# Moving the gate's Silu of the scan stage from the end of one unit to slot 8 of the next

### Which function is being tuned?

```python
xz = x @ in_proj_w.T
xi, z = jnp.split(xz, 2, axis=-1)
xc = _silu(conv_b + causal_conv(xi, conv_w))
dbl = xc @ x_proj_w.T
dt = jax.nn.softplus(dbl[..., :DT_RANK] @ dt_proj_w.T + dt_proj_b)
...
dA = jnp.exp(dt[..., None] * A)
h = dA_t * h + dBu_t          # over time, 16 states for each of 512 channels
y = ys.transpose(1, 0, 2) + xc * D
y = y * _silu(z)              # z: the gate
return y @ out_proj_w.T
```

### What does the change do?

The Silu of unit `i + 1`'s gate block stood on ScalarE after the last slot's decay of unit `i`; now each unit does its own Silu behind the decay of its slot 8, where unit 0 already had it.

```diff
-                        if i == 0 and q == 2 * NJ:
-                            silu_gate(0)
+                        if q == 2 * NJ:
+                            silu_gate(i)
...
-                            if q == QN - 1:
-                                silu_gate(i + 1)
```

### What did one profiled run look like?

How to read it: one execution, slowest core, us unless ns; L and a number is a source line. 1 busy time by engine, 2 the same in 40 slices (tenths; PEclk the granted TensorE clock), 3 DMA queues, 4 the chain that set the end, 5 groups by cost and what they waited for, 6 DMA issues and landing times. The chain is left out here.

```text
span 2691.6 us, 49570 instructions
## 1 busy us (share of the span) xinstructions
PE 2293.0 (85%) x19682; PEld 1564.5 (58%) x19682; DVE 1748.8 (65%) x3198; ACT 1396.1 (52%) x2450; POOL 1152.2 (43%) x612
## 2 busy tenths in 40 slices
PE   5778878778786689999997799999978887788899
PEld 2445545555455534545454598999945554577557
DVE  3899999999999666787877541111236657466533
ACT  4677677676775257676765421111246666233331
POOL 2899989989999624343333202222220000200030
PEclk8988889889787699999998899999989999899999
DMA  5031130230312064443445225555320000200030
GB/s 217 2 133 66 64 139 9 118 127 17 125 72 102 25 177 80 87 93 75 88 81 119 69 106 193 183 187 178 108 76 1 1 1 1 87 17 2 1 112 32
DMA packets 125829, 226.79 MB, mean 84 GB/s; under 512 B 7616, under 2 KB 97216, under 8 KB 109472
## 3 DMA queue, kind: packets, MB, share of 16 engines
q1 hardware_dynamic: 121856, 213.39, 25.2%
q0 software_dynamic: 3744, 10.23, 1.1%
HBM read 201.18 MB, written 22.41 MB: 83 GB/s over the span
## 5 line engine op out<-in xcount | busy, mean ns | idle before, releaser
L213 POOL TENSOR_TENSOR m_h<-m_h,m_bc 128x1024 f32<-128x1024 f32 x256 | 608.7, 2398 | 66.4 <-DVE m_h L560 66.4
L560 DVE TENSOR_TENSOR_SCAN m_h<-m_da,m_h 128x1024 f32<-128x1024 f32 x256 | 577.2, 2273 | 29.8 <-ACT m_da L431 29.8
L431 ACT ACTIVATE m_da<-x_rows,m_a_neg 128x511 f32<-128x511 f32 x512 | 331.5, 680 | 186.9 <-DVE m_h L560 183.7
L290 PE MATMUL m_psy<-m_ident,m_h 128*128 128x128 f32 x2048 | 310.5, 306 | 67.9 <-POOL m_h L213 67.5
L290 PEld LDWEIGHTS m_psy<-m_ident,m_h 128*128 128x128 f32 x2048 | 271.4, 159 | 160.7 <-POOL m_h L213 90.2
L979 POOL TENSOR_SCALAR c_pr<-c_pr,c_share 128x512 f32<-128x512 f32 x128 | 200.4, 1565 | 366.2 <-DVE c_share L1261 366.2
L547 DVE TENSOR_TENSOR m_h<-m_dtx,m_bc 128x1024 f32<-128x1024 f32 x192 | 230.7, 1202 | 7.4 <-PE m_psy L290 4.1
L232 PE MATMUL m_rot<-early_ctx,early_w 128*128 128x512 f32 x240 | 146.9, 744 | 83.8 <-ACT m_gz L407 61.7
L1144 ACT ACTIVATE c_pr<-c_pr,c_low 128x512 f32<-128x512 f32 x256 | 180.9, 707 | 2.9 <-DVE c_low L1253 2.7
L1150 ACT ACTIVATE c_pr<-c_pr,c_share 128x512 f32<-128x512 f32 x128 | 92.3, 721 | 167.3 <-DVE c_share L1261 166.8
L1025 PE MATMUL c_psS<-c_kT,c_qT 64*128 64x512 f32 x512 | 151.2, 668 | 30.8 <-DVE c_low L1253 26.8
(11 more groups left out here) (400 smaller groups left out, 4056.9 us busy)
## 6 DMA issues: line engine op xcount, KB each, us to landing
m_bc<-bc_dram SPq DMA_DIRECT2D x32, 2048.0 KB, 8.4
e_up<-in_up SPq DMA_DIRECT2D x39, 1024.0 KB, 4.9
c_vr<-v_dram SPq DMA_DIRECT2D x128, 256.0 KB, 4.9
v_dram<-c_stage SPq DMA_DIRECT2D x32, 256.0 KB, 2.2
e_down<-in_down SPq DMA_DIRECT2D x8, 1024.0 KB, 11.4
e_down<-y_dram SPq DMA_DIRECT2D x8, 512.0 KB, 7.7
h_w<-in_w SPq DMA_DIRECT2D x2, 2048.0 KB, 13.7
early_w<-in_in_w SPq DMA_DIRECT2D x2, 1024.0 KB, 8.4
```

The lines of the kernel that those rows point to most:

```text
L213: pool.tensor_tensor(hq, hq, bc[:, 1, NP * s:NP * (s + 1), :], ALU.mult).then_inc(p_ready, 1)
L290: mm = pe.matmul(bank[:, t * P:(t + 1) * P], h[:, n % HB, e, t * P:(t + 1) * P], ident[:], start=False, stop=(s == NG - 1 and e == NP - 1) ...
L431: ins = act.activation(da[:, n % 2, e, at:at + L - 1], dt[:, u, j, at:at + L - 1], ACT.Exp, scale=a_neg[:, u, j, NP * s + e:NP * s + e + 1])
L560: dve.tensor_tensor_scan(flat, decay, flat, 0.0, ALU.mult, ALU.add).then_inc(scanned, 1)
```

### How long did it take before?

| | us |
|---|---|
| median of three runs (2692.63 to 2695.63) | 2695.16 |
| profiled execution | 2693.42 |
| its span | 2691.6 |
| VectorE scans (L560, 256 of them), busy | 577.2 |
| ScalarE decays (L431), busy | 331.5 |
| GpSimd products (L213), busy | 608.7 |
| gate's Silu (L412): one activation, eight in all | 1.91 to 1.93 |
| a table load of ScalarE | 1.28 |

### What was expected?

VectorE was taken to set the scan stage's pace, waiting mainly for ScalarE's decays. 2695.2 us less 19.3 for unit starts plus 3 for slot 8 gave 2679 us, range 2673 to 2689.

### What happened to the run time?

The kernel now needs 0.71% less time.

The changed kernel took 2674.23 us (median of four runs, 2671.85 to 2677.79) against 2693.89 us for the kernel before beside it: ratio 0.9929, 95% interval 0.9912 to 0.9947, so 19.7 us off by the medians. The span of the profiled execution went from 2691.6 to 2672.6 us.

The account below looks back on a forecast made before the run.

Parts of the forecast that it names:

- the wait for the first decay of a unit: Scan stage, seven unit starts: 2.25 us three times, about 3.14 four times; all 19.3 us should go.
- the table loads are not saved, only moved: ScalarE: decays stand on both sides of the Silu in either place, so the same 4.48 us return in slot 8.
- the cost of slot 8: Slots 9 or 10: tighter units lose some tenths waiting for decays; 0.4 us a unit allowed, 3 us in seven.
- the 0.16 that was worked out: Unit 2, slot 9: margin in us between the decay's end at 303.25 and VectorE's scan start at 303.41.
- Later stages should only shift: Stages after the scan stage: they only move in time, with no gain or loss entered in the sum.
- The way to end slower: Slot 8: seven units each wait 3.7 us, 25.9 us against 19.3 saved, about 2702 us; chance of slower 0.04.

### Why was the prediction right in its sum, and where a step missed?

The main cause is the wait for the first decay of a unit. A unit of the scan stage has 32 slots, and in each VectorE's scan needs a decay (an Exp) from ScalarE. The prediction said that ScalarE holds that decay back by two table loads and a Silu, 4.48 us, that VectorE is idle for 19.3 us at seven unit starts because of it, and that all of this goes. All of it went: VectorE's wait for decays fell from 29.8 to 10.1 us, and none of the seven waits is left. Three runs bear on the cause. With the Silu done in both places, the seven waits stayed at 19.3 us and the time was that of the kernel before (ratio 0.9995, 0.9981 to 1.0008), so the gain comes from leaving the unit's start, not from arriving in slot 8 (the ninth of the 32). With a plain Copy in the old place, in front of which no table load stood, they shrank to 2.1 us and the kernel was 17 us faster: 1.91 us of work in the same place does little harm without the 2.56 us of loads. With the Silu one decay later than before, behind the first decay, the first scan waited for nothing and the second 4.1 us in all; that kernel gained 12.4 us (8.4 to 16.5).

The prediction said that the table loads are not saved, only moved. That held: two loads of 1.28 us now stand around the Silu in slot 8. The Trainium skill (ScalarE: Activation LUTs, section "What ACT_TABLE_LOAD costs") puts a load at about 1283 ns and a switch to another set at about 2.66 us with its drain. The trace agrees with the load; but the load starts 0.02 us after the decay in front of it ends, and the Silu 1.29 us after the load (292.57 to 293.86 us), with nothing like a drain of 1.38 us between, so here a switch costs about 1.3 us.

The step that missed is the cost of slot 8. It was put at 0.4 us a unit, 3 us in all, from ScalarE's decays of slots 9 and 10 landing late. Its size came near, its place was wrong, so the size is in part luck: 1.9 us in three units, and no wait for a decay in those slots. In unit 2 the decay of slot 9 fitted by 0.82 us, not by the 0.16 that was worked out. The decay of slot 8, behind which the Silu stands, had begun 0.74 us ahead of the scan of slot 7 (291.25 against 291.99 us), where the kernel before had the two within 0.02 us, because ScalarE had its last input copy from TensorE sooner: 1.45 us ahead of that scan, not 0.74. The cost came by way of TensorE: the late copies of the convolution made it idle for 2.13 us in each of units 1 to 6 (0.41 to 1.16 us before), its clock then fell in three of them, and the state sums that VectorE needs for its next inflow were 0.53 to 0.71 us late. Without any Silu in units 1 to 7 the stage's last gate product came 1.7 us earlier than in the changed kernel, which is about that cost from the other side, in one trace of each.

"Later stages should only shift" missed too, by amounts that cancel in part. The end of the scan stage gained some 2.4 us because the sixteen matmuls of an output projection ran in 3.69 us, not 6.10, at the full granted clock; but they took 3.69 us too with the Silu in both places, where the time was that of the kernel before, and with the Copy, where nothing stood in slot 8. So this gain is luck of the one trace of the kernel before, not the change's. Then 2.9 us of the stage's 21.9 were given back in stages whose program hadn't changed. So part of the agreement between 2679 us forecast and 2674.23 measured is made of small terms that nobody forecast.

The way to end slower was a slot 8 in which each unit waits as unit 0 does or longer. Doing the Silu there on top of the old place tested it: the time did not move. Unit 0's 2.4 us belong to its late ScalarE, for which VectorE had waited up to 3.7 us in the slots ahead, not to the slot.

### What carries over to other kernels?

Work on an engine that is busy half the time can be nearly free in one place and cost half its length or more in another (here 0.3 us a unit against 2.25 to 3.15, of 4.48): look at what must land next, how long the engine behind it is itself on the way there, and put the work where that margin exceeds it. Here the margin in slot 8 was read from one decay's end and one scan's start, and the gain was the sum of the waits that ended at the instruction moved away. Follow the delay one engine further as well, because the cost that remained was not where the late engine is waited for directly, but at a third engine that waited in between.

### What did the runs show of the hardware?

TensorE's granted clock can turn a short idle time into a longer one. In the changed kernel it waited 2.13 or 2.14 us for the same buffer in six units. In three, the four convolution matmuls behind that wait took 1.96 us at a granted clock of 1.00 (2.4 GHz); in the other three they took 2.98 to 3.17 us, with a mean clock of 0.58 to 0.60 over the next 4 us, so mostly at the lower level of 1.2 GHz. Only those three made VectorE wait. In the kernel with the Silu in both places the six waits were as long, and the four matmuls took 1.96 us behind three of them and 2.95 to 3.62 behind the others. In the kernel before and the three other kernels the wait was 0.41 to 1.47 us, and all 24 times the four matmuls took 1.95 or 1.96 us. The same amount of idle time doesn't fix the outcome, so it can't be forecast from one row.

VectorE's softplus over 2048 elements took 2.26 us in some units and 3.7 to 4.0 in others of the kernel before, with the same shapes. GpSimd's product (L213) tells why (timeline of the kernel before, units 0 and 1):

```profile
150.83 2.35 POOL L213 TENSOR_TENSOR m_h<-m_h,m_bc 128x1024 f32<-128x1024 f32 x1 [0.46 <-DVE m_h L560]
151.29 4.03 DVE L524 SCALAR_TENSOR_TENSOR x_rows<-x_rows,m_xi 128x2048 f32<-128x2048 f32 x1 [0.54 <-ACT m_xi L398]
...
257.41 2.26 DVE L524 SCALAR_TENSOR_TENSOR x_rows<-x_rows,m_xi 128x2048 f32<-128x2048 f32 x1
257.56 4.33 POOL L213 TENSOR_TENSOR m_h<-m_h,m_bc 128x1024 f32<-128x1024 f32 x1 [0.43 <-DVE m_h L560]
```

Whichever starts first takes its usual time, and the other takes about its own time and the rest of the first one's: 150.83 + 2.35 + 2.26 = 155.44 us, where the softplus ends at 155.32. So it is in all 42 softplus of the six traces: 17 began behind GpSimd and end within 0.12 us of this sum, and the 25 that began first took 2.26 or 2.27 us. Both read two operands from SBUF. The Trainium skill (GPSIMD Engine Reference, section "Specifications") has GpSimd and VectorE share their interfaces to SBUF, with contention when VectorE has two SBUF inputs; the trace agrees with these numbers. It also shows in the unit starts of the kernel before: the three units with a wait of 2.25 us are those behind a long softplus (4.03, 3.74 and 3.76 us), the four with 3.14 those behind a short one. The other kernels in which the unit starts still wait split the same way: none behind a long softplus and 0.42 or 0.43 us behind a short one with the Copy, none and 1.02 us with the Silu one decay later. That the one makes the other was not tried.
